# A TensorE loop for the mode mixing of a spectral convolution, another split of one load, and an early silu table

### Which function is being tuned?

```python
v = gn(x)                                        # 32 groups
res = jnp.einsum('nhwi,io->nhwo', v, res_w) + res_b
x_ft = jnp.fft.rfft2(vt, norm='ortho')           # vt: channels first
out0 = jnp.einsum('nixy,xyio->noxy', x_ft[:, :, :32, :32], W0)
out1 = jnp.einsum('nixy,xyio->noxy', x_ft[:, :, 224:, :32], W1)
y = irfft2(out0 and out1 in their places, zeros elsewhere)
return x + silu(y + res)
```

### Which lines change?

TensorE's mixing products, unrolled over 8 x 8 steps before, become a loop of the engine with 8 rounds of 8 steps; waits then compare with values computed in registers. Of image 0's 64 modes per real and imaginary part, 48 are loaded early and 16 late, instead of 56 and 8, and the early load waits for six stores of each `m` instead of seven. ACT runs one silu on a spare column after it has issued the late load.

```diff
             for m in range(4):
-                sp.wait_ge(mixed_stored[m], 16 * 8)
+                sp.wait_ge(mixed_stored[m], 16 * 7)
             for ri in range(2):
-                sp.dma_start(first_modes[ri * KH:ri * KH + KH - 8].rearrange("p (g t) o -> p g (t o)", t=4),
-                             mixed_out[0, ri, 0:KH - 8]).then_inc(early_loaded, 16)
+                sp.dma_start(first_modes[ri * KH:ri * KH + KH - 16].rearrange("p (g t) o -> p g (t o)", t=4),
+                             mixed_out[0, ri, 0:KH - 16]).then_inc(early_loaded, 16)
...
             for ri in range(2):
-                act.dma_start(first_modes[(ri + 1) * KH - 8:(ri + 1) * KH].rearrange("p (g t) o -> p g (t o)", t=4),
-                              mixed_out[0, ri, KH - 8:KH]).then_inc(late_loaded, 16)
+                act.dma_start(first_modes[(ri + 1) * KH - 16:(ri + 1) * KH].rearrange("p (g t) o -> p g (t o)", t=4),
+                              mixed_out[0, ri, KH - 16:KH]).then_inc(late_loaded, 16)
+            nc.scalar.activation(spare[:, 9:10], const[:, 0:1], ACT.Silu)
...
-            for it in range(8):
+            with pe.Fori(0, 8) as it:
                 for s in range(8):
-                    i = 8 * it + s
-                    pe.wait_ge(dve_blocks, i + 1)
-                    pe.wait_ge(act_blocks, i + 1)
-                    pe.wait_ge(pool_blocks, i + 1)
+                    pe.wait_ge(dve_blocks, 8 * it + s + 1)
+                    pe.wait_ge(act_blocks, 8 * it + s + 1)
+                    pe.wait_ge(pool_blocks, 8 * it + s + 1)
                     pe.wait_ge(w_loaded[s], 32 * (it + 1))
                     if s % 2 == 0:
                         pe.wait_ge(mix_banks, 4 * it + s // 2 + 1)
```

### What did one profiled run look like?

One profiled execution on the slowest core, in us unless ns is written; L12 is line 12 of the kernel. 1 busy time (PEld: TensorE's weight loads), 2 busy tenths in 40 slices (PEclk: granted clock), 3 DMA queues, 4 the chain that ended last, 5 costly groups with the idle time before them and its releaser, 6 DMA issues.

```text
span 1419.2 us, 56831 instructions
## 1 busy us (share of the span) xinstructions
PE 1264.8 (89%) x25666; PEld 846.7 (60%) x25666; DVE 1105.5 (78%) x2148; ACT 590.4 (42%) x844; POOL 114.4 (8%) x121
## 2 busy tenths in 40 slices
PE   5799889888977676766999999999999999999997
PEld 1344444444456576666666666666666666666664
DVE  6899999999866545442887888878878878888896
ACT  1334442443355444433444444434444444444432
POOL 0000000000013222214001001000010010000000
PEclk9999999999999989998999999999999999999999
DMA  9999999999969999987599999999999999999997
GB/s 326 348 349 349 346 348 348 347 348 345 348 213 341 363 361 364 365 257 213 197 406 373 400 373 371 379 343 396 360 362 374 359 369 373 361 359 362 363 404 278
DMA packets 350709, 491.04 MB, mean 346 GB/s; under 512 B 11622, under 2 KB 217478, under 8 KB 350470
## 3 DMA queue, kind: packets, MB, share of 16 engines
q1 hardware_dynamic: 339414, 471.54, 96.3%
q0 software_dynamic: 2208, 7.35, 2.3%
q10 hardware_dynamic: 8848, 8.52, 1.8%
HBM read 344.76 MB, written 142.61 MB: 343 GB/s over the span
## 4 chain that ended last, share of the span: by engine, by line
PE 63%; issue 6%; DVE 0%; ACT 0%; POOL 0%; DVEq 0%; ACTq 0%; POOLq 0%
PE psum L813 18%; PE psum L825 16%; PE psum L836 10%; PE psum L786 10%; PE psum L800 9%; DVE ring L658 0%; ACT work L479 0%; POOL work L350 0%; ACT L479 0%; ACT work L460 0%; DVEq L107 0%; ACT spectrum L486 0%; ACT work L449 0%; DVE spectrum L597 0%; ACT work L459 0%
## 5 line engine op out<-in xcount | busy, mean ns | idle before, releaser
L658 DVE TENSOR_TENSOR ring<-psum,ring 128x512 f32<-128x512 f32 x512 | 328.3, 686 | 145.8 <-PE psum L836 140.7
L479 ACT ACTIVATE work<-psum 128x1024 f32<-128x1024 f32 x256 | 248.4, 1023 | 385.2 <-PE psum L825 385.1
L525 DVE BATCH_NORM_STATS2 cells<-ring 128x6 f32<-128x256 f32 x1024 | 338.8, 416 | 23.2 <-DMA ring<-x 22.9
L652 DVE STREAM_TRANSPOSE work<-ring 128x2048 f32<-128x2048 f32 x128 | 299.8, 2342 | 25.9 <-DMA ring<-x 25.9
L709 PE MATMUL psum<-ring,const 64*64 64x512 f32 x2048 | 241.9, 610 | 34.3 <-DMA ring<-x 21.8
L813 PE MATMUL psum<-work,w_cur 32*64 32x512 f32 x4096 | 261.3, 600 | 2.2 <-issue 0.8
L825 PE MATMUL psum<-const,spectrum 64*128 64x256 f32 x2048 | 250.3, 384 | 0.8 <-ACT spectrum L486 0.8
L836 PEld LDWEIGHTS psum<-const,work 64*128 64x128 f32 x4096 | 156.8, 139 | 106.0 <-issue 93.3
L825 PEld LDWEIGHTS psum<-const,spectrum 64*128 64x128 f32 x2048 | 186.4, 188 | 33.1 <-issue 14.0
L786 PE MATMUL psum<-ring,work 128*64 128x64 f32 x4096 | 142.3, 234 | 66.1 <-issue 64.4
L786 PEld LDWEIGHTS psum<-ring,work 128*64 128x64 f32 x4096 | 137.9, 149 | 70.6 <-issue 69.3
(11 more groups left out here) (64 smaller groups left out, 529.8 us busy)
## 6 DMA issues: line engine op xcount, KB each, us to landing
ring<-x SPq DMA_DIRECT2D x256, 512.0 KB, 8.6
ring<-x SPq DMA_DIRECT2D x128, 1024.0 KB, 9.8
out<-ring SPq DMA_DIRECT2D x127, 1024.0 KB, 7.4
ring<-w SPq DMA_DIRECT2D x128, 512.0 KB, 7.8
mixed_modes<-work ACTq DMA_DIRECT2D x32, 256.0 KB
work<-mixed_modes POOLq DMA_DIRECT2D x14, 512.0 KB, 9.9
out<-ring SPq DMA_DIRECT2D x4, 256.0 KB, 3.8
work<-mixed_modes SPq DMA_DIRECT2D x2, 448.0 KB
```

Of the source, the lines that this page charges most:

```text
L479: nc.scalar.activation(tail_cell[u % 2][:, :, i:i + 3:2, :].rearrange("p m r q -> p r m q"), psum[:, 2 * i:2 * i + 2, :].rearrange("p r (m ...
L525: ins = nc.vector.bn_stats(cells[:, n % 2, two, g:g + 2, :].rearrange("p e k -> p (e k)"), rows[:, :, 2 * g:2 * g + 4].rearrange("p h (e c ...
L652: nc.vector.transpose(xt[u % 2], x_flat[u % USLOTS]).then_inc(xt_ready, 1)
L658: ins = nc.vector.tensor_tensor(row, psum[:, bank, :], row, ALU.add)
```

### What were the times without the change?

| what | value |
| --- | --- |
| time, median of 3 runs | 1419.31 us (1416.96 to 1422.68) |
| the profiled execution, its span | 1420.97 us, 1419.2 us |
| PE, DVE, ACT, POOL busy | 89%, 78%, 42%, 8% |
| mean DMA rate over the span | 346 GB/s |
| stage two: PE busy in 500 to 570 us | 47.71 of 70 us |
| stage three: PE busy in 690 to 720 us | 30.00 of 30 us |

### Did it help?

The kernel needs nearly the same time, 0.3% less.

The changed kernel takes 1414.58 us (median of 20 runs, 1409.16 to 1421.9) against 1418.85 us of the kernel before (20 runs), a ratio of 0.997 with a 95% interval of 0.996 to 0.9981. It is about 4.3 us faster; 1430 us was forecast. The profiled execution has a span of 1414.4 us, 4.8 us less than before.

What follows compares the result with a forecast made beforehand. The prediction took full transfers (363 GB/s) and TensorE's instruction fetches, running level, to bound the mixing. It summed 1419 + 14 (jumps) + 0.5 (late load) - 1 (table) to about 1431 us, and predicted 1430, 8 times in 10 between 1404 and 1449.

Steps and rivals of the forecast that it cites:

- the pauses for fetches of instruction blocks: Mixing, line 786: TensorE's stops between bursts look like 16 KB instruction fetches that queue behind the weights.
- four such blocks: Mixing loop: its body of eight slots is four instruction blocks, expected to be fetched again in each round.
- seven jumps back: Mixing loop: each goes to a block not fetched ahead and costs 2 us, together 14 us.
- register arithmetic for the waits: Mixing loop on TensorE: computing the values to wait for hides in the pauses; no time was charged.
- the other side: Mixing: the loop's body stays near the engine, pauses vanish, the last slots follow the last load; about 1407 us, faster 0.3.
- the last eight slots: End of mixing: they take 22 us with three pauses of about 2 us, although their weights have landed.
- twice the bytes: Image 0's late load, after the last store: the larger late part may cost 0.5 us.
- About 1 us: Silu table, 1.28 us of load before the first silu: moving it off the path gains this much.
- what is won before 667 us reach the end: After the passage to stage three: TensorE is busy without gaps, so earlier gains or losses carry through whole.

### Why was the prediction wrong?

**The main cause.** TensorE's instructions for the mixing products come in blocks of 16 KB for two slots. Unrolled, it stood still behind nearly each block, 2.5 us at full clock. When the last weights had landed, near 618 us, it still had five of the 64 slots to do. As a loop, its instructions came only in the first round: between 453 and 612 us the instruction queue brought 1 packet instead of 25, the pauses went, and the mixing ended right behind the last weights, at 624.5 instead of 635.5 us. With the loop alone the kernel took 1413.9 us against 1418.4 us, and the mixing ended at 622.6 us. In those 159 us TensorE stood still as long as before, 50.1 us against 51.1 us: the stage's pace is that of the transfers, and only the lag was won, four slots of it in the 22.3 us from 451 us on, where TensorE did 726 matmuls without a pause. That a lead of 11 us became 4.3 us is the other half of the cause: the passage to the next stage takes most of it back.

**The step that failed.** The prediction took the pauses for fetches of instruction blocks, which holds. It then had the loop's body, "four such blocks", fetched again in each round, with a further pause of 2 us at each of seven jumps back, together 14 us lost. That term, the only large one, gave the forecast its direction: 11 us slower, where 4.3 us faster was measured. The runs show no block fetched again and no pause at the jump: from 451.4 us TensorE ran 22.3 us and 726 matmuls without one, over a jump. That stretch also shows that the register arithmetic for the waits costs TensorE nothing that can be seen. The Trainium skill, "Runtime: NRT & Kernel Launch", section "Instruction fetch mechanics", gives TensorE 128 KiB for instructions and blocks of 16 KiB; both agree with this, as the body, 512 matmuls at 126 to a block, is by an estimate a little over four blocks, 66 KB. Seven rounds of that are 28 to 29 blocks, and the whole run brought 29 packets fewer, 174 instead of 203. The same section says that a taken branch out of a window of two blocks forces a fetch before execution goes on. Here the trace disagrees: the jump goes back four blocks, and 1 instruction packet was seen in 159 us. The measurement decides.

The sum has a slip as well: 1419 + 14 + 0.5 - 1 is 1432.5 us and not "about 1431". The measured time lies in the stated range only because the range reached down to the other side.

**The other side.** The strongest way to a faster kernel was told rightly in its mechanism, instructions that stay near the engine, and transfers that bind the stage (364 GB/s before, 363 GB/s after), with the last slots following the last weights; 11 us of the 12 us came, though the 22 us that it read for the last eight slots hold seven (448 matmuls). Its time of 1407 us was 7.6 us too low because that lead was carried to the end whole. It goes in these steps, each from the traces of the two kernels. At the first inverse transform 9.7 us of the 11.0 us are left, at the first products of line 825, which take the first unit on to pixels, 4.6 us. The last store takes 6.3 us from its issue to the late load's issue, instead of 2.2 us, as it now shares the queues with two x loads (4 us lost; with the x loads held back it was 2.2 us again). The late load gives 2.8 us back. TensorE, left idle for 6.0 and 4.2 us, is at 1.2 GHz for the first 5 us of the inverse transforms and again behind a pause of 3.15 us, and from the first transform to line 825 it now takes 24.3 us instead of 19.2 us (5.1 us lost). The kernel before paid for an idle stretch too, of 9.6 us, with some 3 us at the lower clock. Of the 5.1 us, 2.6 us are longer pauses and 2.5 us more busy time of the same 512 matmuls (17.82 to 20.35 us). The first products of line 825, still at the lower clock, take 3.78 us instead of 2.00 us, which costs more than the early table gives.

**The clock, shown.** Nine matmuls without use, put into the two idle stretches, kept the granted clock at 2.4 GHz from 636 us on and brought the kernel to 1411.1 us, 3.5 us below the full change. The transforms' busy time fell by 3.5 us, 20.35 to 16.83 us, while their pauses stayed (3.15 us, and 1.70 and 1.53 us).

**The late load.** The prediction had twice the bytes cost 0.5 us; instead the first transform came 6.6 us behind the issue, not 9.4 us, 2.8 us won. In all four kernels with 16 late rows it was 6.5 to 7.0 us, in all three with 8 rows and POOL's load beside it 9.3 to 9.4 us. In the kernel before, the second of the two late loads takes 1.25 us to issue and its packets arrive between 643 and 647 us, after most of the 1 MB that POOL loads for image 1; in the full change both land by 637 us. With POOL's load put behind it, the 8-row form needed only 4.4 us. So its price is the race with that load; why the 8-row form issues more slowly was not tested.

**The table.** "About 1 us" was right: 1.26 us, from two pairs of kernels, from the first products of line 825 to the residual products of the third unit: 10.31 to 9.05 us with the loop and late loads of 8 rows in both, and 10.3 us in the kernel before to 9.0 us with split and table. In the total the first pair differs by 1.1 us (1413.9 to 1412.8 us), less than the intervals can tell.

**Gains that don't add.** With split and table alone 1414.6 us, with the loop alone 1413.9 us, and with all three 1414.6 us. The part that undoes the sum is the passage. By and large the transforms stand the longer the earlier they begin: 5.0 us in all from a start at 634.8 us, 3.15 us from 638.0 us, 3.7 us from 639.3 us (loop alone), 2.1 us from 641.4 us (loop and table), nothing from 645.5 us (split and table alone) and 0.6 us from 647.8 us, with an exception in the kernel before with POOL's load held back, 3.3 us from 642.4 us. Moving the start from 647.8 to 642.4 us in this way left line 825 at 666.8 us (666.9 us before). That these pauses are instruction blocks which come late because x and modes fill the queues fits with their place, at ends of blocks, and with packets of the instruction queue that arrived 2 to 3 us before work went on; no kernel was made that takes these fetches away, so this last point is argued, not shown.

**What held.** The prediction let what is won before 667 us reach the end. At the third unit 3.65 us are left, and the medians differ by 4.3 us. Behind 672 us TensorE has nearly no gaps in either trace (159.2 and 160.0 us busy of the 160 us from 740 us on). Single traces can't check it closer: what they take from the third unit's residual products to the end varies by 6.6 us over the eight kernels.

### What carries over to other kernels?

Where an unrolled TensorE stream under full transfers pauses at each 16 KB of instructions, count the packets of the instruction queue: a loop whose body stays on the chip (about 66 KB did here) takes the pauses away from its second round on, even with waits against register values. In a stage that transfers bind, this wins only the engine's lag behind the last transfer (11 us here), so price the next stage's start before counting it: what is in the queues ahead of the last store, and what clock TensorE has when it comes to it. Test parts alone and together, as here two parts of 4 us each made 4.3 us.

### What did the runs show of the hardware?

- A TensorE loop of 8 rounds with 512 matmuls and as many weight loads in its body (recorded instructions) was fetched once: 1 instruction packet in 453 to 612 us, against 25 unrolled, and 174 against 203 in the whole run.
- TensorE's granted clock over 624 to 636 us was 0.61 with TensorE busy 3.85 us of 12, and 0.90 with it busy 11.32 us; in the 12 us behind, 0.72 and 1.00.
- Over 453 to 612 us TensorE stood still for 51.1 us in pauses of up to 2.9 us in the unrolled kernel, with a granted clock of 0.91, and for 50.1 us before single slots in the looped one, with 1.00.
- Two loads of 64 KB (8 rows each) were issued in 1.95 to 1.96 us, two of 128 KB (16 rows each) in 1.29 us, in every kernel that had them.
